# First six expert tiles from a short list of 24 sequences, with the full list built beside them

### What does this kernel compute?

```python
h = _L0_tok_ref(x, L0_tok_weight, L0_tok_proj)
h = h + _L0_attn_ref(_layernorm(h, axis=-1), L0_attn_ln_w, L0_attn_ln_b, L0_attn_wq, L0_attn_wk, L0_attn_wv, L0_attn_wo)
h = h + _L0_ffn_ref(_layernorm(h, axis=-1), L0_ffn_router_w, L0_ffn_gate_w, L0_ffn_up_w, L0_ffn_down_w)
...
def _moe(hidden_states, router_w, gate_w, up_w, down_w):
    x = hidden_states.reshape(-1, Hd)
    probs = jax.nn.softmax((x @ router_w.T).astype(jnp.float32), axis=-1)
    top_w, top_idx = jax.lax.top_k(probs, TOP_K)
    onehot = jax.nn.one_hot(top_idx, E, dtype=x.dtype)
    w_te = jnp.einsum('tk,tke->te', top_w, onehot)
    g = jnp.einsum('th,eih->tei', x, gate_w)
    u = jnp.einsum('th,eih->tei', x, up_w)
    h = jax.nn.silu(g) * u
    y = jnp.einsum('tei,ehi,te->th', h, down_w, w_te)
```

### Which lines change?

A short list of the first 24 sequences is made in the step `tail == 5`: TensorE ranks their pairs, VectorE picks the first expert's rank of every token and forms 24 one-hot columns, 24 small products write it, and tiles 0 to 5 (all of the first expert) are fetched by it. The full list keeps its arithmetic and moves in among tiles 0 to 5: the ranks behind tile 0's widening, eight groups of one-hot matrices and products spread over tiles 0 to 4, the tokens and experts in tile 4, the rows in tile 5. The pieces of weights go to other tiles: expert 1 is measured half before and half in tile 0, and its pieces are split in tiles 1 to 4; expert 2's pieces 0 to 2 are measured in tile 5, 3 to 5 in tile 6, and its scale is set in tile 7. The ring of one-hot buffers has three places where it had four, and buffers share memory in another way.

```diff
-RING = 4
+RING = 3
...
+        def late_split_in(s):
+
+            return ((), (0, 1), (2, 3), (4,), (5,), ())[s]
...
# GpSimd, in the sequences' step
                 if tail == 5:
+                    eng.wait_ge(av_ps, 2 * SEQS)
+                    for u in range(2):
+                        eng.wait_ge(x2_out[u], 16 * (EARLY // 2))
+                    fetch(tile_at(0))
                     second_weights(0, early_expert[0], 3)
                     second_weights(0, early_expert[0], 4)
+                    fetch(tile_at(1))
...
# TensorE
+            def first_ranks():
+                eng.wait_ge(v_sb, SEQS)
+                eng.wait_ge(q_sb, SEQS)
+                eng.matmul(FB[:, 0:FIRST], before[:, :], both_h[:, 0:EARLY, :].rearrange("p a b -> p (a b)"), start=True, stop=False)
+                eng.matmul(FB[:, 0:FIRST], onesb[:, :], cum_h[:, 0:EARLY, :].rearrange("p a b -> p (a b)"), start=False, stop=True).then_inc(first_ps, 1)
...
+            def first_table():
+                eng.wait_ge(k_sb, SEQS)
+                eng.wait_ge(sum_sb, SEQS)
+                eng.wait_ge(first_row_sb, 2)
+                for g in range(EARLY // GROUP):
+                    eng.wait_ge(first_lo_sb, g + 1)
+                    for c in range(GROUP):
+                        n = g * GROUP + c
+                        mm = eng.matmul(VB[:, 0:2 * SHARE], first_places[g][:, :, c], first_rows[:, :, n], start=(n == 0),
+                                        stop=(n == EARLY - 1), skip_group_check=True)
+                mm.then_inc(first_tab, 1)
...
+                if tail == 5:
+                    first_ranks()
...
                     weigh_values(back, 1)
+                if tail == 5:
+                    first_table()
...
+                if tail == 6:
+                    tokens_turn(tile_at(0))
...
+            def first_step(prev, at, nxt):
+                before = eng.snap(held, min_val=0, max_val=EXPERTS - 1) if prev is not None else None
+                e = expert_at(eng, 0)
+                widen(at, e, 0)
+                if at.i == 1:
+                    next_exponents(1)
+                if 2 <= at.i < 5:
+                    list_columns((0, 3, 5)[at.i - 2])
+                widen(at, e, 1)
+                eng.reg_mov(held, e)
+                if at.i == 4:
+                    list_columns(6)
+                if at.i < SHARE - 1:
+                    tokens_turn(nxt)
+                if at.i == 0:
+                    ranks()
+                else:
+                    if prev.i == 0:
+                        eng.wait_ge(w_lo, PIECES)
+                    narrow(prev, before)
+                if at.i == 2:
+                    list_columns(1)
+                    list_columns(2)
+                if at.i == 3:
+                    list_columns(4)
+                if at.i == 4:
+                    list_columns(7)
+                if at.i == SHARE - 1:
+                    tokens_turn(nxt)
...
# VectorE
+                if tail == 5:
+                    first_slots()
+                    first_columns()
+                if tail == 6:
+                    tile_gains(tile_at(0))
...
+                    first_list()
+                    measure(early_expert[1], 0)
+                    measure(early_expert[1], 1)
...
+            def first_step(prev, at, nxt, after, following):
+                if at.i == 0:
+                    early_expert.append(following)
+                slot_weight(at)
+                if after.i < SHARE or at.i == SHARE - 1:
+                    rows_of(after)
+                if at.i == 0:
+                    tile_counts()
+                eng.wait_ge(gains_sb, at.i + 1)
+                product(at, 0)
+                product(at, 1)
+                if at.i == 0:
+                    measure_next(early_expert[1], 3, 4, 5)
+                    exponents_of(1)
+                if 1 <= at.i < 4:
+                    list_group(2 * at.i - 1)
+                if at.i == 4:
+                    list_group(7)
+                if prev is not None:
+                    result(prev)
+                if at.i < SHARE - 1:
+                    tile_gains(nxt)
+                second_part(at, 0)
+                second_part(at, 1)
+                if at.i == 0:
+                    list_places()
+                    scale_of(1, bank[5][:, 0:2 * P])
+                if at.i < 4:
+                    list_group(2 * at.i)
+                if at.i == 4:
+                    list_tokens()
+                    rows_of(after)
+                    list_experts()
+                if at.i == SHARE - 1:
+                    tile_gains(nxt)
+                    list_rows()
+                    measure_next(following, 0, 1, 2)
```

More of the change, by code:

```diff
@@ L287, in build @@
         onehot_token = [part(TILES, GROUP, dt=F16) for _ in range(RING)]
+        used[0] = lists
+        slots = part(SEQS, EXPERTS)
+        chosen_slots = part(PAIRS, EXPERTS)
+        used[0] = lists
+        past_end = part(TILES, EXPERTS + 1)
+        of_expert = part(TILES, EXPERTS)
+        used[0] = 0
+        first_rank = part(EARLY, EXPERTS)
+        first_pair = part(2 * EARLY, EXPERTS)
+        first_pos, first_pos_i, first_hi_i = part(EARLY), part(EARLY, dt=I32), part(EARLY, dt=I32)
+        first_hi, first_lo = part(EARLY, dt=F16), part(EARLY, dt=F16)
+        first_choice = part(2 * EARLY)
+        first_token = part(EARLY, dt=F16)
+        first_above = part(SHARE)
+        used[0] = 2 * 3 * P
+        first_places = [part(P, GROUP, dt=F16) for _ in range(EARLY // GROUP)]
+        used[0] = 0
+        first_tile = part(SHARE, EARLY, dt=F16)
+        used[0] = EARLY * EXPERTS
+        first_rows = part(2 * SHARE, EARLY, dt=F16)
         chosen_mask = sb("chosen_mask", [P, SEQS, 2, EXPERTS])
@@ L353, in build @@
             sem(n) for n in ("oh_lo", "oh_hi", "oh_token", "tab_mm"))
+        first_ps, first_lo_sb, first_row_sb, first_tab = (
+            sem(n) for n in ("first_ps", "first_lo_sb", "first_row_sb", "first_tab"))
         m_sb, both_sb, counted = sem("m_sb"), sem("both_sb"), sem("counted")
@@ L395, in weight_piece, with is_first @@
             return scaled[:, 2 * UNIT:], down_s[:, e, u, :], down_part(e, u, 0), down_part(e, u, 1)
+        def is_first(at, first, last):
+            return at is not None and isinstance(at.i, int) and first <= at.i < last
         def tile_at(t):
@@ L416, in group @@
                 return experts(j + 1 if j + 1 < EXPERTS else None, j + 2 if j + 2 < EXPERTS else None)
[L418 to L421, removed]
+            for j in range(2):
+                of = group(j)
+                for s in range(SHARE):
+                    tile(SHARE * j + s, of, s)
+            with eng.Fori(2, EXPERTS - 2) as j:
                 of = experts(j + 1, j + 2)
@@ L552, in second_weights, with fetch @@
                 eng.tensor_tensor(lo, whole, hi, ALU.subtract).then_inc(w_lo, 1)
+            def fetch(at):
+                wait(eng, xeT_ps, at.i - 1)
+                wait(eng, w_slot, at.i - 1)
+                waits_apart(eng, (hashed, 5), (tidx, at.i + 1))
+                eng.indirect_dma_start(
+                    out=xe[:, at.u, :], out_offset=None, in_=xs[0:EARLY * SEQ, :] if is_first(at, 0, SHARE) else xs,
+                    in_offset=bass.IndirectOffsetOnAxis(ap=tok_idx[:, at.u:at.u + 1], axis=0),
+                ).then_inc(xe_in[at.u], 16)
             early_expert = []
@@ L647, in step @@
             def step(prev, at, nxt, after, prep, s):
-                if at is not None and after is not None:
+                if at is not None and after is not None and not is_first(after, SHARE, SHARE + 1):
                     fetch(after)
                 if prep is not None:
-                    for n in split_in(s - 1) if s > 0 else (0,):
-                        second_weights(*prep, n)
+                    if is_first(at, 0, 2 * SHARE):
+                        now = late_split_in(s - 1) if s > 0 else ()
+                    else:
+                        now = split_in(s - 1) if s > 0 else (0,)
+                    for n in now:
+                        second_weights(*prep, n)
+                if is_first(after, SHARE, SHARE + 1):
+                    for u in range(2):
+                        eng.wait_ge(x2_out[u], 16 * (SEQS // 2))
+                    fetch(after)
+                if is_first(prev, SHARE, SHARE + 1):
+                    eng.wait_ge(row_sb, 2)
+                    for u in range(2):
+                        eng.wait_ge(hid_out[u], 16 * (SEQS // 2))
                 if prev is not None:
@@ L770, in turn, with tokens_turn @@
                 mm.then_inc(done, 1)
+            def tokens_turn(at):
+                eng.wait_ge(xe_in[at.u], 16 * (at.k + 1))
+                wait(eng, xeT_sb, at.i)
+                if is_first(at, 1, 2):
+                    eng.wait_ge(hid_sb, SEQS)
+                target = turned_first if is_first(at, 0, 1) else turned_x
+                for c in range(2 * KC):
```

(175 more changed lines are left out.)

218 lines of the change are left out of this document (91 added, 127 removed).

### What did one profiled run look like?

The page is one execution under the profiler, slowest core; times in us unless marked ns, Lnnn a source line. Parts: engine busy times, 40 slices in busy tenths (PEclk is TensorE's granted clock), DMA queues, the critical chain, the costliest instruction groups (busy, mean ns, idle before and its releaser), DMA issues. The chain is left out here.

```text
span 827.4 us, 29610 instructions
## 1 busy us (share of the span) xinstructions
PE 764.2 (92%) x9561; PEld 648.6 (78%) x9562; DVE 634.1 (77%) x1916; ACT 554.0 (67%) x1385; POOL 481.0 (58%) x668
## 2 busy tenths in 40 slices
PE   4999999999999988845899999999999999999995
PEld 2677777777777766523899999998999999999994
DVE  2379888998899989769778888897877756566563
ACT  1377777888787866761678878687877555555552
POOL 5346656666666654352567777776777545454543
PEclk9599999999999999865999999999999999999999
DMA  4604994111111111010123232222223232323232
GB/s 112 186 15 135 261 257 129 35 34 35 49 34 34 34 33 31 18 42 13 27 41 48 46 44 45 40 46 41 45 45 46 49 52 38 51 40 49 44 46 26
DMA packets 48966, 49.57 MB, mean 60 GB/s; under 512 B 14736, under 2 KB 43408, under 8 KB 48880
## 3 DMA queue, kind: packets, MB, share of 16 engines
q0 software_dynamic: 15680, 20.80, 15.8%
q1 hardware_dynamic: 33200, 27.69, 11.6%
HBM read 30.60 MB, written 17.86 MB: 59 GB/s over the span
## 5 line engine op out<-in xcount | busy, mean ns | idle before, releaser
L907 PE MATMUL bank<-region,gu_all 128*128 128x128 f16 x4686 | 276.2, 219 | 5.7 <-ACT region L1142 3.2
L907 PEld LDWEIGHTS bank<-region,gu_all 128*128 x4686 | 266.4, 97 | 14.4 <-issue 11.3
L629 POOL DMA_INDIRECT out_hidden<-region,row_idx x71 | 118.6, 1671 | 75.9 <-DVE region L1588 43.8
L931 PE MATMUL bank<-down_all,region 128*128 x1207 | 143.3, 273 | 3.4 <-DVE region L1570 2.5
L1558 DVE SCALAR_TENSOR_TENSOR region<-bank,tile_gain,region 128x384 f32<-128x384 f32 x142 | 86.7, 616 | 62.2 <-ACT region L1165 48.7
L1162 ACT ACTIVATE region<-bank,tile_gain 128x384 f32<-128x384 f32 (+1 forms) x142 | 74.7, 526 | 86.2 <-PE bank L907 83.4
L931 PEld LDWEIGHTS bank<-down_all,region 128*128 128x128 f16 x1207 | 114.9, 98 | 16.7 <-issue 4.6
L618 POOL DMA_INDIRECT region<-normed_tokens,tok_idx x71 | 71.3, 1005 | 70.0 <-DVE tok_idx L1529 19.4
L1251 DVE TENSOR_REDUCE region<-bank 128x4 f32<-128x512 f32 x128 | 85.1, 686 | 19.4 <-PE bank L737 17.2
L543 POOL DMA_INDIRECT region<-in_emb,gathered_idx x64 | 65.1, 1017 | 35.1 <-POOL gathered_idx L540 25.3
L747 PE MATMUL bank<-ident,region 128*128 128x128 f32 x512 | 81.8, 284 | 1.3 <-ACT region L1033 1.3
(11 more groups left out here) (236 smaller groups left out, 1388.0 us busy)
## 6 DMA issues: line engine op xcount, KB each, us to landing
gu_all<-in_gate_up SPq DMA_DIRECT2D x16, 352.0 KB
normed_tokens<-x_row SPq DMA_DIRECT2D x32, 129.0 KB, 2.4
gu_all<-in_gate_up SPq DMA_DIRECT2D x16, 256.0 KB
down_all<-in_down SPq DMA_DIRECT2D x8, 512.0 KB
out_hidden<-hidden SPq DMA_DIRECT2D x32, 128.0 KB, 2.3
region<-normed_tokens,tok_idx POOLq DMA_INDIRECT x71
out_hidden<-region,row_idx POOLq DMA_INDIRECT x71, 3.9
region<-in_emb,gathered_idx POOLq DMA_INDIRECT x64, 2.6
```

What stands on the lines that cost most here:

```text
L629: eng.indirect_dma_start(out=out, out_offset=bass.IndirectOffsetOnAxis(ap=row_idx[:, at.u:at.u + 1], axis=0), in_=y_s[:, at.u, :], in_offs ...
L907: mm = eng.matmul(out, parts[c][w_part], xe_t[:, at.u, (x_part * KC + c) * P:(x_part * KC + c + 1) * P], start=(c == 0 and x_part + w_part ...
L931: mm = eng.matmul(bank[6][:, 0:D], h_part[:, half, c * P:(c + 1) * P], parts[c][w_part], start=(half == 0 and c == 0 and h_part is h_hi an ...
```

### How fast was the old version?

| | before |
|---|---|
| time, median of 3 | 831.78 us |
| profiled execution: its own time, span | 829.12 us, 827.4 us |
| PE busy | 764.2 us (92%) |
| DVE busy | 634.1 us (77%) |
| ACT busy | 554.0 us (67%) |
| POOL busy | 481.0 us (58%) |
| PE, down product (L931) on the chain that ended last | 9% |
| PE, gate and up product (L907) on that chain | 19% |

### Faster or slower?

New time over old: 1.0124, so slower.

The changed kernel took 843.66 us (median of 4 runs, 836.67 to 845.76), the kernel before 832.88 us on the same occasion (4 runs, 826.13 to 834.01): ratio 1.0124, 95% interval 1.0077 to 1.0172. It is slower by 1.24%, clear of zero though not of 1%, and the time lies outside the predicted range. The profiled execution took 841.57 us, its span is 839.8 us, 12.4 us over that of before.

The account below looks back on a forecast made before the run. The prediction took VectorE's work to bound tiles 0 to 11, with TensorE pacing as before after that. 831.8 us less 4.7 gained by tile 6 plus 2 taken back in tiles 6 to 11 gave 829 us, range 819 to 839.

Parts of the forecast that it names:

- The early start: Tile 0: short list of about 8 us fits VectorE's idle time; matmuls start near 366 us instead of 393.94.
- That VectorE uses it up: Tiles 0 to 5: VectorE has little room beside them, so 5 us are gained, not 28.
- the bare sum of busy times: From 375 us VectorE owes about 24 us of list and 29.4 of six tiles; tile 6's first product near 429.
- The step that decided the sign: Tiles 6 to 11: about 5.5 us more measuring and scale make 35 us of VectorE work in 35, taking back 2.
- The sum: Whole kernel: 831.8 - 4.7 + 2 = 829 us, with TensorE pacing as before after tile 11.
- The way to a slower time: First six tiles: program-order waits and TensorE's low clock add 2 us each, about 842 us; slower by over 1%: 0.24.

### Why was the prediction wrong?

The predicted time was 829 us, from an early start that is nearly used up by VectorE; measured were 843.66 us, against 832.88 before.

**The early start was right.** The prediction put tile 0's first matmuls near 366 us, VectorE's start on the full list near 375, and named the short list as fitting where VectorE idles. Measured: 367.45 and 374.50 us. TensorE starts its tiles 26.49 us earlier.

**That VectorE uses it up was right, its size was not.** From 375 us on, VectorE was to owe 24 us of list and 29.4 us of six tiles, 53.4 in all, so that tile 6's first product would come at 429. It came at 438.03, 63.5 us after 374.50. The step that failed is the bare sum of busy times, with waits put at nothing. VectorE was in fact busy for 52.40 of the 63.5 us, near the 53.4 of the sum, but by luck: 6.2 us of these are three instructions that took 2.23, 2.88 and 2.39 us instead of 0.42 to 0.45 while GpSimd subtracted weights, so that VectorE's own work, at about 46.2 us, was priced 7 us too high. The other 11.1 us it stood idle, 9.04 of them in three waits (4.92 and 2.17 for ScalarE's second activation, which stands behind weight pieces, 1.95 for TensorE). Work and waits partly replace each other: with the two waits for ScalarE cut from 7.09 to 4.16 us, by splitting the weight pieces in other groups, tiles 0 to 5 went from 62.73 only to 61.77 us, while 5.5 us of added VectorE work (one one-hot matrix of each group written twice) made them 5.34 us longer. TensorE starts tile 6 at 430.18 us, 0.43 us before the old kernel, and not 5 us before it.

**The step that decided the sign: tiles 6 to 11.** The prediction priced the late work on the second expert's weights (half of its measuring in tile 6, its scale in tile 7) at 5.5 us more VectorE work, which would fit into these tiles and take back 2 us. It took 11.22 us: 47.29 us for six tiles instead of 36.07. This late schedule is the main cause of the slowdown. With that schedule alone put into the old kernel, and the list left whole ahead of the tiles, the kernel took 840.46 us against 831.82, 8.64 us slower (by the interval of the ratio, 5.2 to 11.4), of the 10.8 us that the whole change lost. In that kernel VectorE was busy 5.14 us more in tiles 6 to 11, so the amount of work was priced well; but the tiles took 8.48 us more, and not 2. The step that failed is that the work would fit into VectorE's idle time. Measuring three pieces and forming exponents comes between tile 6's product and its second part; TensorE waits for these exponents between the halves of tile 7; the scale comes between tile 7's two products, and ScalarE's first pieces wait 2.40 us for it, ahead of its second activation and of the copy of tokens that TensorE needs for tile 8; the next pieces wait 2.33 us for GpSimd, ahead of the same for tile 9. A tile passes through all engines, each in program order, so late items lengthen the tile: tiles 7, 8 and 9 took 10.61, 8.53 and 7.40 us instead of 5.79, 5.78 and 6.42, the last one at a lower clock (5.48 us for 66 matmuls that take 3.86 at a granted clock of 1.00). With expert 2's measuring cut to a few columns these six tiles took 43.61 us, and with the pieces regrouped too (2 alone, 3 and 4 together), 41.07 us and 835.97 us in all. Of the remaining 5.0 us over 36.07, 2.67 lie in tile 7, behind which TensorE waits 2.41 us for the copy behind the pieces that wait for the scale, 1.08 in tile 6 and 1.59 in tile 11, with the others 0.3 below. That the scale's place costs the 2.67 us is read from this wait; no run moved the scale alone.

**The sum.** The prediction had the change 2.7 us faster; by the two spans it was 12.4 us slower. Of these 15.1 us, 4.3 arose up to tile 6's start (0.43 us gained instead of 4.7), 9.2 in tiles 6 to 11 (11.22 instead of 2) and 1.6 behind them.

**The way to a slower time was named, in the wrong tiles.** The prediction gave 842 us for it, from 2 us more in each of the first six tiles. Such waits were there, and the granted clock over these tiles was 0.82 instead of 0.96, but they only used up the early start; what made the kernel slower than before lay in tiles 6 to 9 (35.27 us instead of 24.09), where the prediction had only counted work. It gave slower by over 1% a chance of 0.24.

What stays open: 1.61 us of the 12.4 us between the two spans lie behind tile 12, where both kernels do the same work, and no run was made for them. How tiles 0 to 5 would run with VectorE's one-hot work away from GpSimd's subtractions was not tried.

### What carries over to other kernels?

Work moved off the path of one engine has to be paid by the engine that does it: here TensorE's gap of some 26 us was the picture of a busy VectorE, and VectorE came to tile 6's first product 4.35 us later than before (438.03 against 433.68). When filling such a gap displaces other work, price that work where it lands, by the tile's chain through all engines and not by a sum of busy times: some 5 us that seemed to fit into 35 cost 8.5 alone in the old kernel, and 11.2 with the list's work just ahead of them. Try the displaced part alone in the old kernel first; here that kernel was 8.64 us slower, where the whole change lost 10.8.

### What did the runs show that was not expected?

VectorE's instructions with two inputs in SBUF were held up while GpSimd ran its subtraction of weights. The one-hot instruction of 568 float16 elements took 0.45 us alone, 2.88 us beside one subtraction and 4.47 us beside two that GpSimd ran back to back. In the changed kernel the three instructions held up ended 0.29 to 0.32 us after the subtraction, at 4.47 us again 0.32 us after the second one. The Trainium skill, page "SBUF — State Buffer", section "Who interferes with whom", says that a VectorE instruction with two SBUF inputs contends with a GpSimd instruction that reads SBUF, and calls the port pair that they share an exclusive lock. The traces agree with it in these numbers: the instruction isn't slowed by a share, it ends with the other. By the records, whose starts on GpSimd are rough, VectorE's instruction had begun 0.58 us before the subtraction (413.41 against 413.99) and was held up all the same. The effect isn't new with the change and isn't confined to two inputs: in the old kernel a cast of 71 elements beside such a subtraction took 1.76 us, where the changed kernel's takes 0.27.

```profile
391.17 1.76 DVE L1541 CAST exp_of<-region 1x71 int32<-1x71 f32 x1
```

The profile counts the time held up as busy, so a sum of busy times holds it unseen. Moving waits about can also make new ones: with weight piece 2 split alone and pieces 3 and 4 together, one wait of VectorE was 2.36 us shorter, and an instruction that had taken 2.88 us took 4.47.

The same first stage took up to 9 us more or less from trace to trace (tile 0 at 363.28 to 372.26 us in the changed kernel and its variants). The first 200 us already differ; these are the windows of two kernels, first that with small measurements, then that with regrouped pieces, with the granted clock third from the end:

```profile
0.00:200.00 200.00, 184.11 (x1859) 135.62 (x1860) 157.33 (x504) 137.47 (x432) 117.13 (x237) 0.97 0.44 124
0.00:200.00 200.00, 185.19 (x1767) 135.50 (x1768) 149.79 (x479) 131.14 (x411) 111.81 (x226) 0.92 0.44 122
```

A difference of 3 us between two of these kernels is told by intervals inside the traces, not by one time each. There is one trace for each kernel, so the shift can't be put down to the kernel: the runs of the one with both edits, small measurements and regrouped pieces, alone spread from 829.55 us (granted clock 0.975 over the whole run) to 838.60 us (0.957). Why the first stage is granted another clock stays open.
